# A transformer layer with experts: projections merged with the patch matrix, biases and positions moved between engines

**Profiler page.** The page is one execution under the profiler, slowest core; times in us unless marked ns, Lnnn a source line. Parts: engine busy times, 40 slices in busy tenths (PEclk is TensorE's granted clock), DMA queues, the critical chain, the costliest instruction groups (busy, mean ns, idle before and its releaser), DMA issues. The chain is left out here.

```text
span 1381.2 us, 33034 instructions
## 1 busy us (share of the span) xinstructions
PE 1295.1 (94%) x8946; PEld 1188.9 (86%) x8947; DVE 1184.9 (86%) x3453; ACT 641.1 (46%) x1275; POOL 806.0 (58%) x811
## 2 busy tenths in 40 slices
PE   7799999999999999999999996889999989999995
PEld 6688888888888888888888886889999989999994
DVE  3589999998999989989999898988888878888885
ACT  2122323213223232132231325768877778888882
POOL 1235666656656667566665664655555546665565
PEclk9899999999999999999999999999999999999998
DMA  8501221211212112112121125889999878778872
GB/s 299 180 32 48 73 71 55 88 47 64 79 47 80 63 60 83 47 72 71 52 87 52 63 78 193 282 292 324 334 322 320 297 242 253 249 236 245 246 242 97
DMA packets 84857, 209.34 MB, mean 152 GB/s; under 512 B 15872, under 2 KB 25376, under 8 KB 84256
## 3 DMA queue, kind: packets, MB, share of 16 engines
q1 hardware_dynamic: 58624, 135.20, 31.0%
q0 software_dynamic: 26176, 73.47, 14.1%
HBM read 97.42 MB, written 84.90 MB: 132 GB/s over the span
## 5 line engine op out<-in xcount | busy, mean ns | idle before, releaser
L1407 POOL DMA_INDIRECT records<-rec,place_of x256 | 267.3, 1044 | 130.0 <-issue 67.9
L1646 PE MATMUL pair<-x_hi,w_sb 128*128 128x256 f32 x1152 | 227.7, 290 | 9.3 <-DMA w_sb<-every 8.4
L1667 PE MATMUL pair<-every,g_hi 128*128 x1152 | 223.3, 287 | 9.0 <-DVE raw L1796 6.0
L785 ACT ACTIVATE kt_sb<-pair,key_scale 128x256 f32<-128x256 f32 x128 | 50.1, 474 | 377.0 <-PE pair L551 377.0
L1839 POOL DMA_INDIRECT partial<-raw,row_of x144 | 142.3, 988 | 110.0 <-DVE raw L1796 74.2
L1646 PEld LDWEIGHTS pair<-x_hi,w_sb 128*128 128x128 f32 x1152 | 186.9, 194 | 12.1 <-DMA w_sb<-every 5.4
L1839 POOL DMA_INDIRECT out<-raw,row_of x144 | 144.2, 1002 | 90.2 <-DVE raw L1796 46.0
L1667 PEld LDWEIGHTS pair<-every,g_hi 128*128 128x128 f32 x1152 | 186.9, 194 | 11.2 <-issue 11.0
L1667 PE MATMUL pair<-every,g_lo 128*128 x576 | 164.4, 285 | 0.0
L1646 PE MATMUL pair<-x_lo,w_sb 128*128 128x256 f32 x576 | 164.2, 285 | 0.0
L1709 ACT ACTIVATE pair<-pair,b_sb 128x256 f32<-128x256 f32 x288 | 118.7, 448 | 60.8 <-PE pair L1646 38.4
(11 more groups left out here) (205 smaller groups left out, 3262.6 us busy)
## 6 DMA issues: line engine op xcount, KB each, us to landing
x_in<-records SPq DMA_DIRECT2D x144, 272.0 KB
w_sb<-every SPq DMA_DIRECT2D x72, 512.0 KB
raw<-partial SPq DMA_DIRECT2D x72, 256.0 KB
x_sb<-x_fm SPq DMA_DIRECT2D x32, 512.0 KB, 3.6
records<-rec,place_of POOLq DMA_INDIRECT x258, 2.4
raw<-w SPq DMA_DIRECT2D x16, 256.0 KB, 5.0
records<-pads SPq DMA_DIRECT2D x2, 1904.0 KB
records<-pads SPq DMA_DIRECT2D x14, 272.0 KB
```

Of the source, the lines that this page charges most:

```text
L1407: pool.indirect_dma_start(records, bass.IndirectOffsetOnAxis(ap=place_of[:, j, n, c:c + 1], axis=0), rec[:, j, c, :], None).then_inc(scatt ...
L1646: mm = pe.matmul(hidden(j)[:, f, rows], w[:, h, k, f * P:(f + 1) * P], x[:, o, k, rows], start=(n == 0), stop=(n == 3 * KC - 1))
L1667: mm = pe.matmul(dst, x[:, o, k, c * P:(c + 1) * P], w, start=(n == 0), stop=(n == 3 * KC - 1))
```

**Old kernel.**

| what | value |
|---|---|
| median of 3 runs | 1385.38 us (1381.33 to 1390.58) |
| profiled execution, its time | 1383.03 us |
| its span | 1381.2 us |
| busy: TensorE, VectorE | 1295.1, 1184.9 us |
| busy: ScalarE, GpSimd | 641.1, 806.0 us |
| setup, 0 to 62 us: TensorE busy, DMA share | 45.44 us, 0.80 |
| token phase, 200 to 700 us: TensorE, VectorE, ScalarE, GpSimd busy | 484.21, 456.72, 137.90, 319.77 us |
| expert phase, 870 to 1381 us: TensorE busy, DMA share | 476.89 us, 0.81 |

**Reference program.**

```python
restored = patches(x + pos_emb)                       # [16, 1024, 256]
h = concat([cls_tok, restored @ dense_w + dense_b])   # [16, 1025, 256]
a = layernorm(h)
Q, K, V = rope(a @ W_Q), rope(a @ W_K), a @ W_V
h = h + ((Q @ K.T) * decay_mask) @ V                  # causal, factor 0.96875 per step
n = layernorm(h)
# the top 2 of softmax(n @ router_w.T), weights renormalised:
h = h + n + sum_e combine[:, e] * (gelu(n @ w1[e] + b1[e]) @ w2[e] + b2[e])
```

**Modification.** The centred patch matrix is multiplied with the query, key and value matrices in the setup, and the three products are then made from the pixels (`x_hi`, `x_lo`, now two buffers each) instead of from the transposed `h0`. So `transpose_a`, `split_a` and `low_a` go. The bias of the values enters as one more matrix product over all 128 rows; ScalarE adds the biases of keys and queries in PSUM, and VectorE's rotation waits for that. GpSimd adds the positions to the pixels in SBUF, between its two rotations; `take_h0` adds the patch bias where `add_position` added `posw`. The setup is reordered to fit.

```diff
 features(i, j, m), values(i, j):
-                x = (lambda k: a_hi[:, k, :]), (lambda k: a_lo[:, k, :])
+                (the same with x_hi[j], x_lo[j])
...
-                    mm = split_product(own_bank(pair[2], pair[3], c), x, w, True)
+                    dst = own_bank(pair[2], pair[3], c)
+                    pe.matmul(dst, ones_row[:, :], bias_pair[:, :], start=True, stop=False)
+                    mm = split_product(dst, x, w, True, begin=False)
...
 setup, tensor:
+            def merge(dst, weight):
+                for k in range(KC):
+                    for j in range(KC):
+                        mm = pe.matmul(dst(k), dense_t[:, j, k * P:(k + 1) * P], weight(j), start=(j == 0),
+                                       stop=(j == KC - 1))
+                mm.then_inc(merged_mm, 1)
...
 turn, tensor:
                     scores(i, j)
-                if lives(i, j, 1):
-                    transpose_a(image(i, j, 1), parity(j, 1))
                 if lives(i, j, 0):
                     state_steps(i, j)
...
 scalar:
-                act.wait_ge(x_loaded, 16 * own(i, j))
-                wait(act, h0_mm, 2 * own(i, j, -1))
-                wait(act, x_lo_done, own(i, j, -1))
-                act.activation(x_hi[:, :, :], x_sb[:, :, :], ACT.Copy).then_inc(x_hi_done, 1)
-
-            def split_a(i, j):
-
-                wait(act, q_mm, 2 * own(i, j, -1))
-                copy_banks(lambda m: a_hi[:, m, :], pair[3], at_mm, 2 * both(i, j, -1), a_hi_done)
+                act.wait_ge(x_summed, own(i, j))
+                wait(act, q_mm, 2 * own(i, j, -2))
+                act.activation(x_hi[j][:, :, :], x_sb[:, :, :], ACT.Copy).then_inc(x_hi_done, 1)
+
+            def add_bias(i, j, m):
+
+                src, mm = ((pair[1], k_mm), (pair[0], q_mm))[m]
+                for f in range(KC):
+                    act.wait_ge(mm, 2 * own(i, j, -1) + f + 1)
+                    act.activation(src[:, f, :], src[:, f, :], ACT.Identity, bias=qk_bias[:, 1 - m, f:f + 1])\
+                        .then_inc(biased, 1)
...
 turn, scalar:
                 if lives(i, j, 0):
+                    add_bias(i, j, 0)
                     copy_v(i, j)
+                    add_bias(i, j, 1)
...
                     copy_kt(i, j)
-                if lives(i, j, 1):
-                    split_a(image(i, j, 1), parity(j, 1))
...
 vector:
-                    dve.tensor_tensor(h0[:, j, 2 * m:2 * m + 2, :], buf[:, :, 0:DX], posw[:, at:at + 2, :], ALU.add)\
-                        .then_inc(h0_done, 1)
+                    dve.tensor_tensor(h0[:, j, 2 * m:2 * m + 2, :], buf[:, :, 0:DX],
+                                      bias_sb[:, :].unsqueeze(1).to_broadcast([P, 2, DX]), ALU.add).then_inc(h0_done, 1)
...
-            def low_a(i, j):
-
-                wait(dve, q_mm, 2 * own(i, j, -1))
-                for m in range(2):
-                    dve.wait_ge(a_hi_done, 2 * both(i, j, -1) + m + 1)
-                    dve.tensor_tensor(a_lo[:, m, :], pair[3][:, m, :], a_hi[:, m, :].bitcast(F32), ALU.subtract)\
-                        .then_inc(a_lo_done, 1)
...
             def rotate(i, j, m):
-                dve.wait_ge(mm, 2 * own(i, j))
+                dve.wait_ge(biased, 4 * own(i, j, -1) + 2 + 2 * m)
...
 gpsimd:
+            def add_position(i, j):
+
+                pool.wait_ge(x_loaded, 16 * own(i, j))
+                pool.tensor_tensor(x_sb[:, :, :], x_sb[:, :, :], pos_sb[:, :, j * W:(j + 1) * W], ALU.add)\
+                    .then_inc(x_summed, 1)
...
             def turn(i, j):
                 if lives(i, j, 0):
                     rotate(i, j, 0)
+                if lives(i, j, 2):
+                    add_position(image(i, j, 2), j)
                 if lives(i, j, 0):
                     rotate(i, j, 1)
```

More of the change, by code:

```diff
@@ L161, in phase1 @@
         x_sb = sb("x_sb", [P, KC, W])
-        x_hi = sb("pixels_hi", [P, KC, W], F32R)
-        x_lo = sb("pixels_lo", [P, KC, W], F32R)
+        x_hi, x_lo = [None, None], [None, None]
+        x_hi[0] = sb("pixels_hi0", [P, KC, W], F32R)
+        x_lo[0] = sb("pixels_lo0", [P, KC, W], F32R)
         dense_hi = sb("dense_hi", [P, KC, DX], F32R)
         dense_lo = sb("dense_lo", [P, KC, DX], F32R)
-        posw = sb("posw", [P, S // P, DX])
+        pos_sb = sb("pos_sb", [P, KC, S])
+        sb("pixels_end", [P, 64])
         qkv_hi = sb("qkv_hi", [P, QKV], F32R)
         qkv_lo = sb("qkv_lo", [P, QKV], F32R)
-        a_hi = sb("a_hi", [P, KC, W], F32R)
-        a_lo = sb("a_lo", [P, KC, W], F32R)
+        x_hi[1] = sb("pixels_hi1", [P, KC, W], F32R)
+        x_lo[1] = sb("pixels_lo1", [P, KC, W], F32R)
         rope_sb = sb("rope_sb", [P, 4, NJ, W])
@@ L214, in phase1 @@
         before_states = z_sb[:, 1:, :, :].rearrange("p c k n -> p (c k n)")
-        pos_sb = before_states[:, 0:KC * S].rearrange("p (k s) -> p k s", k=KC)
-        qkv_sb = before_states[:, KC * S:KC * S + QKV]
+        qkv_sb = before_states[:, 0:QKV]
         def query_key(buf):
@@ L268, in phase1 @@
         s0 = sb("s0", [P, 1])
+        dense_c, bias_c = by_cos[:, 0, :, D:2 * D], by_cos[:, 1, :, D:D + P]
+        a0_t = by_sin[:, 1, 1, 0:D].rearrange("p (k n) -> p k n", k=KC)
+        sums = sb("sums", [P, KC + 1])
+        qk_bias = sb("qk_bias", [P, 2, KC])
+        bias_hi = sb("bias_hi", [P, DX], F32R)
+        bias_pair = sb("bias_pair", [P, DX], F32R)
+        ones_row = sb("ones_row", [P, P], F32R)
         early_loaded, loaded = sem("early_loaded"), sem("loaded")
@@ L274, in phase1 @@
         half_set = sem("half_set")
-        mean_set, mean_mm, centred = sem("mean_set"), sem("mean_mm"), sem("centred")
+        mean_set, sums_done, centred = sem("mean_set"), sem("sums_done"), sem("centred")
+        x_summed, merged_mm, ones_set = sem("x_summed"), sem("merged_mm"), sem("ones_set")
+        bias_mm, bias_split, biased = sem("bias_mm"), sem("bias_split"), sem("biased")
         qkv_split = sem("qkv_split")
@@ L280, in phase1 @@
         ext_mm, ext_done = sem("ext_mm"), sem("ext_done")
-        posw_mm, posw_done = sem("posw_mm"), sem("posw_done")
         h0_mm, h0_done = sem("h0_mm"), sem("h0_done")
@@ L288, in phase1 @@
         cls_normed, normed = sem("cls_normed"), sem("normed")
-        at_mm, a_hi_done, a_lo_done = sem("at_mm"), sem("a_hi_done"), sem("a_lo_done")
+        at_mm, cls_turned = sem("at_mm"), sem("cls_turned")
         q_mm, k_mm, v_mm = sem("q_mm"), sem("k_mm"), sem("v_mm")
@@ L454, in tensor, with split_product @@
         def tensor(pe, experts):
-            def split_product(dst, x, w, x_stationary, low_ready=None):
+            def split_product(dst, x, w, x_stationary, begin=True):
                 passes = [(k, 0, b) for k in range(KC) for b in (1, 0)] + [(k, 1, 0) for k in range(KC)]
                 for n, (k, a, b) in enumerate(passes):
-                    if a == 1 and k == 0 and low_ready:
-                        low_ready()
                     lhs, rhs = (x[a](k), w[b](k)) if x_stationary else (w[b](k), x[a](k))
-                    mm = pe.matmul(dst, lhs, rhs, start=(n == 0), stop=(n == len(passes) - 1))
+                    mm = pe.matmul(dst, lhs, rhs, start=(begin and n == 0), stop=(n == len(passes) - 1))
                 return mm
@@ L489, in project @@
                 for c in range(TILES):
-                    x = [lambda k, half=half: half[:, k, c * P:(c + 1) * P] for half in (x_hi, x_lo)]
+                    x = [lambda k, half=half: half[:, k, c * P:(c + 1) * P] for half in (x_hi[j], x_lo[j])]
                     w = [lambda k, half=half: half[:, k, :] for half in (dense_hi, dense_lo)]
@@ L494, in project @@
                         mm.then_inc(h0_mm, 1)
[L496 to L504, removed]
             def features(i, j, m):
                 dst, done = ((pair[0], q_mm), (pair[1], k_mm))[m]
-                x = (lambda k: a_hi[:, k, :]), (lambda k: a_lo[:, k, :])
+                x = (lambda k: x_hi[j][:, k, :]), (lambda k: x_lo[j][:, k, :])
                 if m == 1:
                     wait(pe, z_done, states_through(i, j, -2) + 2 if lives(i, j, -1) else 0)
-                    pe.wait_ge(a_hi_done, 2 * both(i, j))
                 else:
@@ L522, in features @@
                          for half in (qkv_hi, qkv_lo)]
-                    low_ready = (lambda: pe.wait_ge(a_lo_done, 2 * both(i, j))) if m == 1 and f == 0 else None
-                    split_product(dst[:, f, :], x, w, False, low_ready).then_inc(done, 1)
+                    split_product(dst[:, f, :], x, w, False).then_inc(done, 1)
             def values(i, j):
@@ L529, in values @@
                 for c in range(TILES):
-                    x = [lambda k, half=half: half[:, k, c * P:(c + 1) * P] for half in (a_hi, a_lo)]
+                    x = [lambda k, half=half: half[:, k, c * P:(c + 1) * P] for half in (x_hi[j], x_lo[j])]
                     w = [lambda k, half=half: value(half)[:, k, :] for half in (qkv_hi, qkv_lo)]
```

(197 more changed lines are left out.)

**Outcome.** The kernel now needs 5.5% more time.

| what | before | after |
|---|---|---|
| median | 1386.18 us (4 runs) | 1463.63 us (1455.33 to 1465.03, 4 runs) |
| profiled execution, its span | 1381.2 us | 1461.2 us |
| last product of a key or query rotation on VectorE starts at | 830.40 us | 910.14 us |
| GpSimd busy | 806.0 us | 876.5 us |

The ratio of after to before is 1.0547, with a 95% interval of 1.0494 to 1.06. The change made the kernel 77 us slower. The first query rotation's last product starts at 55.5 us before and 56.2 us after, the last of the token phase 79.7 us later than before: the loss lies in the turns, not in the setup or the expert phase.

What follows compares the result with a forecast made beforehand. The prediction took a closed loop of VectorE and TensorE to pace the 25 us turn. About 2.5 us held less 0.9 us saved, over 28 turns, cost about 48 us: 1433 us, range 1392 to 1462.

Steps and rivals of the forecast that it cites:

- 28 turns: Token phase: the turns that have both a router and an addition, over which the net loss was counted, about 48 us.
- 0.9 us saved: Each turn's loop: VectorE's two low parts of the normalised block go, 1.28 us, of which 0.9 us was counted.
- A closed loop: Token phase: VectorE's steps, then TensorE's, then VectorE's states again pace each 25 us turn; TensorE waits 0.78 us before projecting.
- The addition holds VectorE until it ends: In the router: GpSimd's addition, 2.58 us, holds VectorE for its length, delaying what follows the comparison some 2.5 us.
- ScalarE's bias passes fall into its idle time: Turns: ScalarE's added bias passes fall into idle time, ahead of where VectorE would start the rotations; no size given.
- TensorE's eight transposes lie in the shadow of ScalarE's key copies: Turns: TensorE's eight transposes go, but they lie in the shadow of ScalarE's key copies; no size given.
- The other side: Turns: VectorE slips ahead of the addition, the 0.78 us wait vanishes in 31 turns, 1361 us; faster by over 1%: 0.14.

**Why the prediction had the main cause right and the loss too small.**

The main cause of the loss is the place of GpSimd's position addition. It runs while VectorE works through the router on SBUF operands, and one small VectorE operation is held until the addition ends: 2.42 us instead of about 0.2 in one turn. With nothing but that call moved behind the rotation of the queries the kernel took 1383.1 us instead of 1463.6 us (before: 1386); with the positions left out altogether, 1379.9 us.

The prediction added up 28 turns of about 2.5 us held less 0.9 us saved, and came to 48 us; the loss was 77 us. What the runs show in place of this sum, as an estimate: 60.7 us held (VectorE's busy time with the addition in the router, 1202.2 us, less that with it moved, 1141.5 us), 20 us of a slower TensorE clock, which the sum put at nothing, and of the 25 us saved (28 times 0.9) only 3 us left (1386 us before, 1383.1 us with the addition moved).

- *A closed loop through VectorE and TensorE paces the turn, and TensorE's wait before the projection shows it.* Right: this wait went from 0.78 us to 2.3 us a turn.
- *The addition holds VectorE until it ends, about 2.5 us, as the key rotation did with the small comparison before (1.19 us against 0.22).* Right: the held operation took 2.42 us in one turn and 2.15 us in another. With another order on ScalarE it was another operation, a cast of 4 elements a partition, that took 2.39 us. The Trainium skill, SBUF — State Buffer, section "SBUF: two separate sides", says that VectorE and GpSimd share one pair of SBUF ports as an exclusive lock: a VectorE operation with two SBUF inputs waits when a GpSimd operation that reads SBUF has it, and so does one in a two-port mode. The trace agrees for the rotations and the addition: products of two SBUF operands (2.42 us) and casts in SBUF (2.15, 2.39 us) were held, while a reciprocal (0.18 us) and sums with one operand in PSUM (0.70 us) were not. For GpSimd's power operation it does not agree, as told at the end.
- *Net of 0.9 us saved, 1.6 to 1.7 us a turn in 28 turns, 48 us.* This is the step that missed. The hold itself was a little smaller than forecast (60.7 us in all, 2.2 us a turn, against 2.5), but the saving was mostly lost and the clock came on top, as the next two points tell.
- *ScalarE's bias passes fall into its idle time.* That counted ScalarE's time and not its order. The router's exponentials stand behind the bias of the queries in ScalarE's program, and VectorE waited 1.9 us for them in 10 of 18 turns. Part of that is not extra, since in those turns the key rotation no longer holds VectorE's earlier operations. Taking the exponentials first gave back 30 us with the addition in its place (1433.2 us), some 13 us of it, by an estimate from the slow projections (5 instead of 13), through the clock, and 13.4 us with the addition late (1369.7 us). So of the saving of 25 us, 3 us were left with the addition moved, and 16.5 us with the exponentials first as well.
- *TensorE's clock, a term that the sum did not have.* TensorE's projection of the next block takes 3.1 to 3.3 us. In 13 of 30 turns it took 4.4 to 5.6 us: the granted clock stood at 0.50 of full speed, the lower level of 1.2 GHz, after TensorE had waited 2.1 to 3.0 us for VectorE. That is some 20 us in all, and with the addition moved the clock was back at 1.00 in the turns and no projection was slow. No run took the clock's part away by itself.
- *TensorE's eight transposes lie in the shadow of ScalarE's key copies.* Right: with them gone TensorE waits 0.55 us at a time for these copies.
- *The other side: VectorE slips past the addition and TensorE's wait vanishes, for 1361 us.* It did not happen where the change put the addition. With the addition moved and the exponentials first, TensorE's wait for the rotation products did vanish, at 1369.7 us. So in that order the change is worth about 1.2% (0.9883, 0.9848 to 0.9918). Which of its parts gives this, the low parts or the transposes that go or another, no run shows.

**What to carry to other kernels.**

Before moving elementwise work to an idle GpSimd, look at what VectorE does in that gap: here small products and casts on SBUF operands were held to the end of GpSimd's elementwise instruction, sums with an operand in PSUM were not, and moving the call by one position was worth 80 us. An engine with idle time still has an order: ask what in its program now stands behind the added work. A wait of TensorE can cost more than its length: here the clock fell after 13 of them, for some 20 us.

**What the runs showed of the hardware.**

GpSimd's power operation on 4 elements a partition takes 1.06 us and reads SBUF, and it did not hold VectorE: three operations on SBUF operands ran at 0.20 to 0.23 us inside it (525.33 to 525.92, in the kernel with the exponentials first), where the instructions of 512 and 1024 elements held such operations to their end. By the Trainium skill, SBUF — State Buffer, section "SBUF: two separate sides", the pair of ports is locked for the whole instruction, which would have held at least the two of them with two SBUF inputs. Here the measurement decides, and what the hold goes by instead was not tried. The addition of 1024 elements took 2.34 us, a little less than two rotation halves of 1.29 us.
